# A decoder on one core: score banks, output layout and weight inspection in the self-attention stage

## The diff under test

In self-attention the scores have three PSUM banks instead of two, and the slots are written out one by one instead of in loops of four. Queries are taken with a stride of 8 for the maxima, so that a slot's 128 x 8 maxima are already in the order of a row when they are read partition by partition: GpSimd splits them and DMA writes the two rows from 128 partitions, with no turn on TensorE. The outputs leave undivided, feature-major, in five DMAs a slot, the sums apart; `stage_finish` spreads the reciprocals of the sums over the features with a selection product and multiplies on VectorE, where it had turned the outputs back. Stack loads are 8 DMAs a slot and no longer 12. GpSimd also fetches each of the 24 blocks of feed-forward weights during attention, one a slot, and marks in four operations which are whole; the feed-forward stage reads the mark ahead of its first chunk. Removed with this are `max_turn`, `out_turn`, `max_row`, `normalise`, `sum_low` and the check behind chunk 0, all in the listing above.

```diff
+            pool.memset(G.sel[:], 0.0).then_inc(zeroed, 1)
+            pool.wait_ge(zeroed, 3)
+            heads = G.sel[:].rearrange("h k (g d) -> h k g d", d=DH)
+            pool.affine_select(out=heads, in_=heads, compare_op=ALU.not_equal, fill=1.0, base=0,
+                               pattern=[[-8, 2], [-1, 8], [0, DH]], channel_multiplier=1).then_inc(zeroed, 1)
...
-        for place, part in enumerate(order):
+        for place, parts in places:
             row = base + place * DH
-            sp.dma_start(stack[row:row + DH].bitcast(F32), src[part, n.times(1)]).then_inc(ready, 16)
+            rows = (parts.stop - parts.start) * DH
+            sp.dma_start(stack[row:row + rows].bitcast(F32), src[parts, n]).then_inc(ready, 16)
...
+    STEPS = SLOTS * NKT
+    LEAD = NKT + NKT // 2
+    LAG = 1
+    SB = 3
     ROWS = PAIRED + 2
-    STACK_LOADS = 12
-    HALF = NKT // 2
-    STEP_O, STEP_M = 2, 4
+    Q_PLACES = ((0, slice(0, 1)), (1, slice(0, 2)))
+    K_PLACES = ((0, slice(0, 2)), (2, slice(0, 1)))
+    STACK_LOADS = 8
+    OUTS = 16 * 5
...
-        max_rows = sb("max_rows", [TPB, 4, 2, P], F32R)
+        max_parts = sb("max_parts", [P, 4, 2, TPB], F32R)
         out_raw = sb("out_raw", [P, 2, 2 * P], F32)
-        inv_sum = sb("inv_sum", [P, 2, 2, 4], F32)
         pm = psum("ps_max", [P, 2, 2 * CH], F32)
-        pscore = psum("ps_score", [P, 2, CH], F32)
+        pscore = psum("ps_score", [P, SB, CH], F32)
         po = psum("ps_out", [P, CH], F32)
-        pmisc = psum("ps_misc", [P, CH], F32)
...
             def rows(n):
-                r = n.ring()
-                sp.wait_ge(row_done, n.times(1, 1))
+                r = n % 4
+                sp.wait_ge(max_split, n + 1)
                 for part in range(2):
                     sp.dma_start(q_stack[PAIRED + part:PAIRED + part + 1, r, :].bitcast(F32),
-                                 max_rows[:, r, part, :].bitcast(F32)).then_inc(rows_in[r], 16)
+                                 max_parts[:, r, part, :].bitcast(F32)).then_inc(rows_in[r], 16)
...
+            def out(s):
+                b, h = s // HEADS, s % HEADS
+                p = h % 8 * DH
+                sp.wait_ge(out_read, s + 1)
+                sp.dma_start(G.sums[h:h + 1, b, :], out_raw[DH::VW, s % 2, :]).then_inc(out_filed[s % 2], 16)
+                for j in range(4):
+                    sp.dma_start(G.A_fm[p:p + DH, 2 * b + h // 8, j * 2 * P:(j + 1) * 2 * P],
+                                 out_raw[j * VW:j * VW + DH, s % 2, :]).then_inc(out_filed[s % 2], 16)
...
+            for s in range(SLOTS):
+                if s >= 1:
+                    out(s - 1)
+                if s + 1 < SLOTS:
+                    rows(s + 1)
+                if s + 4 < SLOTS:
+                    sp.wait_ge(score_made, 2 * NKT * (s + 1))
+                    load(s + 4)
+            out(SLOTS - 1)
+            for par in range(2):
+                sp.wait_ge(out_filed[par], OUTS * (SLOTS // 2))
...
+            def fetch(u):
+                n = unit_cols(u)
+                src = G.ffn_units[u] if u < UNITS - UNITS_D else G.ffn_w3[u - (UNITS - UNITS_D)]
+                pool.dma_start(G.w_raw[:, u % 2, 0:n], src).then_inc(weights_in[u % 2], 16)
+            def inspect(u):
+                n = unit_cols(u)
+                w = G.w_raw[:, u % 2, 0:n]
+                pool.wait_ge(weights_in[u % 2], 16 * (u // 2 + 1))
+                pool.tensor_copy(nearest[:, 0:n], w).then_inc(whole_step, 1)
+                pool.wait_ge(whole_step, 4 * u + 1)
+                pool.tensor_tensor(w, w, nearest[:, 0:n], ALU.subtract).then_inc(whole_step, 1)
+                pool.wait_ge(whole_step, 4 * u + 2)
+                pool.tensor_scalar(whole[:, 0:n], w, 0.0, None, ALU.is_equal).then_inc(whole_step, 1)
+                pool.wait_ge(whole_step, 4 * u + 3)
+                pool.tensor_tensor(G.all_whole[:, 0:n], G.all_whole[:, 0:n], whole[:, 0:n],
+                                   ALU.mult).then_inc(whole_step, 1)
+                pool.wait_ge(whole_step, 4 * u + 4)
+                if u + 2 < UNITS:
+                    fetch(u + 2)
             def copy_values(n):
-                if not n.known() or n.c >= 4:
-                    pool.wait_ge(pv_done, n.times(NKT, -3 * NKT))
-                pool.tensor_copy(values[:, n.ring(), :, 0:DH], G.V[:, n.times(1), :, :]).then_inc(values_in, 1)
-            run_slots(pool, 0, SLOTS - 1, 4, SLOTS - 1, copy_values)
+                if n >= 4:
+                    pool.wait_ge(pv_done, NKT * (n - 3))
+                pool.tensor_copy(values[:, n % 4, :, 0:DH], G.V[:, n, :, :]).then_inc(values_in, 1)
+            def split_max(n):
+                r = n % 4
+                pool.wait_ge(max_done, NKT * (n + 1))
+                pool.tensor_copy(max_parts[:, r, 0, :], neg_max[:, r, :]).then_inc(max_hi, 1)
+                pool.wait_ge(max_hi, n + 1)
+                pool.tensor_tensor(max_parts[:, r, 1, :], neg_max[:, r, :], max_parts[:, r, 0, :].bitcast(F32),
+                                   ALU.subtract).then_inc(max_split, 1)
+            for n in range(SLOTS):
+                split_max(n)
+                if n < UNITS:
+                    inspect(n)
+                if n >= 1 and n + 3 < SLOTS:
+                    copy_values(n + 3)
...
+                mm = pe.matmul(pm[:, u % 2, h * CH:(h + 1) * CH], q_stack[rows, r, m::TPB],
+                               k_stack[rows, r, h * CH:(h + 1) * CH], start=True, stop=True)
                 if h == 1:
                     mm.then_inc(max_made, 1)
...
+            def score(i, h):
+                s, t, g = i // NKT, i % NKT, 2 * i + h
+                r = s % 4
+                if g >= SB:
+                    pe.wait_ge(exp_done, g - SB + 1)
+                pe.matmul(pscore[:, g % SB, :], k_stack[0:ROWS, r, t * P:(t + 1) * P],
+                          q_stack[0:ROWS, r, h * CH:(h + 1) * CH], start=True, stop=True).then_inc(score_made, 1)
...
+            for i in range(STEPS):
+                for h in range(2):
+                    score(i, h)
+                    if i + LEAD < STEPS:
+                        max_half(i + LEAD, h)
+                if i >= LAG:
+                    pv(i - LAG)
+            for i in range(STEPS - LAG, STEPS):
+                pv(i)
...
+                act.wait_ge(pv_done, NKT * (s + 1))
+                if s >= 2:
+                    act.wait_ge(out_filed[s % 2], OUTS * (s // 2))
+                act.activation(out_raw[:, s % 2, :], po[:, 0:2 * P], ACT.Copy).then_inc(out_read, 1)
+            for i in range(STEPS):
+                for h in range(2):
+                    g = 2 * i + h
+                    act.wait_ge(score_made, g + 1)
+                    if h == 0 and i >= EB:
+                        act.wait_ge(pv_done, i - EB + 1)
+                    act.activation(probs[:, i % EB, h * CH:(h + 1) * CH], pscore[:, g % SB, :], ACT.Exp).then_inc(exp_done, 1)
+                    if i % NKT == LAG - 1 and h == 0 and i >= NKT:
+                        read_out(i // NKT - 1)
...
+            for u in range(STEPS):
...
+            for par in range(2):
+                dve.wait_ge(out_filed[par], OUTS * (HEADS // 2))
+            dve.reciprocal(G.sums[:, 0, :], G.sums[:, 0, :]).then_inc(G.inverted, 1)
...
+                if resonance:
+                    pe.wait_ge(G.inverted, 1 if c < 2 else c)
+                    for k in range(2):
+                        if c >= 1:
+                            pe.wait_ge(turn_read, 2 * c - 1 + k)
+                        pe.matmul(ps_t[:, k, :], G.sel[:, k, :], G.sums[:, c // 2, c % 2 * CH:(c % 2 + 1) * CH],
+                                  start=True, stop=True).then_inc(turned, 1)
+                    return
...
-                if i < CHUNKS and not memory:
+                if i < CHUNKS and source == "heads":
...
+            def divide(c):
+                for k in range(2):
+                    dve.wait_ge(turned, 2 * c + k + 1)
+                    dve.tensor_tensor(G.AT[:, k, c * CH:(c + 1) * CH], ps_t[:, k, :],
+                                      G.A_fm[:, c // 2 * 2 + k, c % 2 * CH:(c % 2 + 1) * CH],
+                                      ALU.mult).then_inc(turn_read, 1)
+            if resonance:
+                for c in range(2, CHUNKS):
+                    half = G.sums[:, 1, c % 2 * CH:(c % 2 + 1) * CH]
+                    dve.reciprocal(half, half).then_inc(G.inverted, 1)
             for i in range(CHUNKS + 1):
+                if resonance and i < CHUNKS:
+                    divide(i)
...
-            chunk(0, True)
             pe.wait_ge(exact_col, 1)
             pe.transpose(pp[0:1, 0, 0:P], exact[:], G.ident[:]).then_inc(exact_row, 1)
             pe.wait_ge(exact_done, 1)
             all_exact = pe.value_load(exact_i[0:1, 0:1], min_val=0, max_val=1)
             with pe.If(all_exact == 1):
+                chunk(0, False)
                 with pe.Fori(1, CHUNKS) as c:
```

(181 more changed lines are left out.)

11 lines of the change are left out of this document (5 added, 6 removed).

## The program it belongs to

```python
q = split_heads(holo_linear(x, basis_q, phase_q, amp_q))      # k and v alike
attn = jnp.einsum('bhqd,bhkd->bhqk', q, k) * scale
attn = jax.nn.softmax(attn, axis=-1)
out = jnp.einsum('bhqk,bhkd->bhqd', attn, v)
out = out.transpose(0, 2, 1, 3).reshape(Bsz, Ls, C)
return holo_linear(out, basis_o, phase_o, amp_o)
...
h = jax.nn.silu(_tlin(x, w1_w, w1_s)) * _tlin(x, w2_w, w2_s)  # 256 -> 1024
h = jax.nn.gelu(_tlin(h, h1_w, h1_s), approximate=False)      # 1024 -> 1024
h = jax.nn.gelu(_tlin(h, h2_w, h2_s), approximate=False)
return _tlin(h, w3_w, w3_s)                                   # 1024 -> 256
```

## Baseline

| what | value |
|---|---|
| profiled execution, its time / its span | 1624.98 us / 1623.3 us |
| PE, DVE, ACT, POOL busy share of the span | 81%, 64%, 54%, 13% |
| mean granted TensorE clock | 0.889 |
| self-attention, first and last score product | 88.2 us, 464.1 us |
| stage behind it, first turn | 467.95 us |
| DVE in a slot beside the maxima: reciprocal, quotient, rounded row, its rest | 0.20, 0.29, 0.27, 0.28 us |
| first product of feed-forward chunk 0 / of chunk 1 | 688.93 us / 816.66 us |
| POOL's copy of one slot's values | 0.29 us |

### Profiler output for the unedited kernel

How to read it: one execution, slowest core, us unless ns; L and a number is a source line. 1 busy time by engine, 2 the same in 40 slices (tenths; PEclk the granted TensorE clock), 3 DMA queues, 4 the chain that set the end, 5 groups by cost and what they waited for, 6 DMA issues and landing times. The chain is left out here.

```text
span 1623.3 us, 25868 instructions
## 1 busy us (share of the span) xinstructions
PE 1311.9 (81%) x7901; PEld 776.8 (48%) x7901; DVE 1039.4 (64%) x2076; ACT 877.8 (54%) x1483; POOL 210.2 (13%) x354
## 2 busy tenths in 40 slices
PE   5689999999997277699989999979425578874885
PEld 1324444444344033588878788854114233343663
DVE  3368999999937276633365666627988567744547
ACT  3347777777755166566565757526512335643232
POOL 0000000000000011020020202033560100022400
PEclk9559999999998599799999999989767779986997
DMA  9412222223102320133334534300000421104001
GB/s 346 153 39 75 64 75 62 78 61 77 40 1 74 89 73 33 40 106 102 90 118 123 161 118 158 127 2 1 0 0 1 117 66 53 45 14 144 10 1 65
DMA packets 74938, 121.80 MB, mean 75 GB/s; under 512 B 23627, under 2 KB 44012, under 8 KB 74356
## 3 DMA queue, kind: packets, MB, share of 16 engines
q1 hardware_dynamic: 74484, 119.89, 24.4%
q0 software_dynamic: 384, 1.05, 0.2%
HBM read 100.11 MB, written 20.34 MB: 74 GB/s over the span
## 5 line engine op out<-in xcount | busy, mean ns | idle before, releaser
L705 DVE TENSOR_REDUCE a_neg_max<-a_ps_max 128x1 f32<-128x1024 f32 x256 | 307.7, 1222 | 63.7 <-PE a_ps_max L602 52.6
L689 ACT ACTIVATE a_probs<-a_ps_score 128x512 f32<-128x512 f32 x512 | 277.9, 595 | 116.2 <-PE a_ps_score L619 112.8
L1609 PE MATMUL f_ps_h<-f_h_hi,f_w_hi 128*128 128x512 f32 x640 | 252.4, 394 | 8.8 <-DVE f_w_lo L1600 4.4
L1609 PE MATMUL f_ps_h<-f_h_lo,f_w_hi 128*128 128x512 f32 x640 | 250.9, 392 | 0.0
L619 PE MATMUL a_ps_score<-a_q_stack,a_k_stack 50*128 50x512 f32 x512 | 222.8, 485 | 5.8 <-DMA a_q_stack<-a_max_rows 5.6
L602 PE MATMUL a_ps_max<-a_k_stack,a_q_stack 48*128 48x512 f32 x512 | 218.2, 494 | 9.5 <-DMA a_k_stack<-k_parts 8.1
L630 PE MATMUL a_ps_out<-a_probs,a_values 128*32 128x256 f32 x2048 | 168.9, 402 | 0.4 <-ACT a_probs L689 0.4
L619 PEld LDWEIGHTS a_ps_score<-a_q_stack,a_k_stack 50*128 50x128 f32 x512 | 91.1, 190 | 130.6 <-ACT a_probs L689 113.1
L1600 DVE TENSOR_TENSOR f_w_lo<-w_raw,f_w_hi 128x1024 fp32r<-128x1024 f32 (+1 forms) x96 | 111.7, 1165 | 51.9 <-ACT f_w_hi L1595 51.8
L1609 PEld LDWEIGHTS f_ps_h<-f_h_hi,f_w_hi 128*128 128x128 f32 x640 | 121.3, 190 | 38.2 <-DVE f_w_lo L1600 4.8
L1609 PEld LDWEIGHTS f_ps_h<-f_h_lo,f_w_hi 128*128 128x128 f32 x640 | 121.3, 190 | 24.9
(11 more groups left out here) (335 smaller groups left out, 2210.0 us busy)
## 6 DMA issues: line engine op xcount, KB each, us to landing
w_raw<-in_ffn_units SPq DMA_DIRECT2D x80, 512.0 KB, 3.3
a_q_stack<-q_parts SPq DMA_DIRECT2D x192, 64.0 KB, 2.2
a_k_stack<-k_parts SPq DMA_DIRECT2D x192, 64.0 KB, 2.2
qx_parts<-p_split_parts SPq DMA_DIRECT2D x32, 192.0 KB, 2.4
q_parts<-ps_split_parts SPq DMA_DIRECT2D x8, 512.0 KB
k_parts<-ps_split_parts SPq DMA_DIRECT2D x8, 512.0 KB
w_raw<-in_ffn_w SPq DMA_DIRECT2D x16, 256.0 KB, 2.6
wmat<-in_wmat SPq DMA_DIRECT2D x1, 3584.0 KB, 15.2
```

What stands on the lines that cost most here:

```text
L689: act.activation(probs[:, e, h * CH:(h + 1) * CH], pscore[:, h, :], ACT.Exp).then_inc(exp_done, 1)
L705: dve.tensor_reduce(neg_max[:, n.ring(), m:m + 1], pm[:, m % 2, :], AX_X, ALU.max, negate=True).then_inc(max_done, 1)
L1609: mm = pe.matmul(out, w[:, slot, wcols], x, start=(first and n == 0), stop=(last and n == len(pairs) - 1))
```

## Forecast, written ahead of the run

Attention slots were taken as bound by DVE's reductions coupled with PE steps, and by POOL's inspection in 24 slots. From 1619.9 us, minus 20 (attention), minus 43 (feed-forward chunk 0), plus 9 (stage behind attention): 1566 us, range 1538 to 1594.

## On the chip

Change in run time: +10.2%.

The changed kernel takes 1790.0 us (median of 4 runs, 1766.9 to 1803.43) where the kernel before took 1618.01 us in the same comparison: ratio 1.1016, 95% interval 1.0909 to 1.1123. The forecast was 1566 us (1538 to 1594). The changed kernel is slower by about a tenth, and the profiled execution (1766.9 us) has a span of 1764.8 us against 1623.3 us.

A forecast was written before the change was run, and what follows sets the result against it.

The forecast's parts named there:

- A slot of 10.3 us at full clock: Self-attention, one head: eight DVE reductions (about 10.0 us) coupled with PE steps of about 1.25 us, down from 11.48 us.
- The 20 us to be gained in attention: Self-attention: gain taken as 20 us, not the 37 of 32 quick slots, because POOL inspects weights in 24 slots.
- GpSimd at about 11 us a slot: Self-attention, 24 slots: inspection, values' copy, split and load's issue on POOL take about 11 us, near the old slot.
- The strongest way to slower: Self-attention: POOL's chain of split, inspection and next split takes 14 us in 24 slots, giving 1637 us; slower had chance 0.05.
- The first of the four feed-forward chunks, 43 us saved by two products instead of three: Feed-forward chunk 0: two products save about 45 us, the check delays its start by 1 to 2; net 43 us.
- The stage behind attention, 9 us longer by the prediction: Stage after self-attention: DVE gets eight products of 0.7 us and reciprocals, and waits for last outputs by DMA: about 9 us.

## Review

### Why the prediction was wrong

**The main cause of the 172 us lost** is the merging of the stack loads, to which the prediction gave no term at all. It counted what the change did to the engines and left the loads out as a smaller count of the same transfers. As written, a merged load is 2 parts by 16 rows by 1024 columns, and it is spread over two of the 16 DMA engines instead of all. Put alone into the kernel before, the merging makes it 1838.5 us from 1621.4. With the loads of the changed kernel split again into 12 and nothing else changed, 1790 comes down to 1612.0. With the leading dimensions of the merged loads exchanged, so that each is 16 rows by 2 parts, the kernel takes 1592.4; its parts land in other rows, so this shows the time and is not a kernel to use.

The Trainium skill has the rule for it (DMA: Bandwidth & Descriptors, section Why a DMA increments its semaphore by 16 and not by 1): the number of engines is the largest one up to 16 that divides the slowest dimension of both sides that isn't 1. By that rule, source 2 and destination 32 give 2 engines, 16 and 32 give 16. The runs agree: a busy share of one to two tenths of the engines with 2 outermost, bursts of most of them with 16, and 178 and 198 us between the medians. That it is two fits the semaphore updates in the changed kernel's trace: the four loads of a slot that are not merged account for 64 of its 76, which leaves three for a merged load, two engines and one for the rest of the count. The trace does not name the engines.

**How slow loads became lost time.** The rows of maxima are two small DMAs issued on the same queue, each with 16 updates of its semaphore. With the merged loads about, they landed up to 13.7 us after issue, against 3.6 at most with the loads split. Of their 32 updates in the slot that starts at 323.18 us, 28 came by 315.70 us and the last four, which fits two for each DMA, only at 322.55 to 323.13 us: the parts on two engines waited behind stack loads. An estimate says why these two do not catch up: the four merged loads of a slot are 128 packets of 4 KB, a packet took 0.17 us (the median from 313.5 to 321.8 us), and two at a time that is 11 us, about as long as a slot at full clock. PE stood still up to 6.7 us in mid-stage and 20.7 us ahead of the first score, and after such waits its clock fell to half. In the changed kernel a slot mostly took 17 to 17.5 us (rows issued at 332.82 and 350.31 us), against 11.4 at full clock. The prediction had no term for the clock either.

**A slot of 10.3 us at full clock**, where it had been 11.48, was expected from a third score bank and from taking four small operations off DVE, and was wrong even with sound loads. With the loads split, a slot at full clock took 11.4 us, as much as before: 84 reductions in 120 us in both, here the kernel before from 240 to 360 us.

```profile
L705 DVE TENSOR_REDUCE a_neg_max<-a_ps_max 128x1 f32<-128x1024 f32 x84 | 101.0, 1222 | 9.6 <-PE a_ps_max L602 5.2 <-DVE a_max_rows L714 2.5
```

DVE's four small operations did leave it, but the queries with a stride of 8 make a weight load of the maxima take 0.32 us instead of 0.18, and a step of PE 1.37 us where 1.25 had been assumed. With the loads split and the queries taken without the stride (each query then has another one's maximum subtracted) the slot fell to 11.0 us, not to 10.3, and 0.7 us of it was PE waiting for the rows of maxima (7.8 us in 120). The prediction had read the new access pattern as free, and had no wait for the rows. It also took the third score bank to end the scores' wait for exponentials. With the loads split, the weight loads of the scores still waited 105.8 us for them, where the kernel before had 113.1:

```profile
L666 PEld LDWEIGHTS a_ps_score<-a_q_stack,a_k_stack 50*128 50x128 f32 x512 | 83.3, 203 | 128.4 <-ACT a_probs L711 105.8
```

How much of the slot that wait costs no run shows.

**The 20 us to be gained in attention** came out as a loss even without the merged loads: with the loads split, attention from first score to last output took 397.2 us against 378.0. About 50 us of it ran at half clock, at 17.5 us a slot instead of 11.4, which by these rows costs some 17 to 19 us; the rest is even. That is most of why 1612.0 us is still 46 us above the forecast: 39 us are attention, a loss of 19 where a gain of 20 was taken.

**GpSimd at about 11 us a slot**, for the inspection of weights and its other work, was too high. Measured, the cast took 1.03 us, the subtraction 2.13 (2.7 assumed), the test for whole numbers 2.78 (up to 3.3), the product 2.12 (2.7), the issue 0.60, the values' copy 0.29, the split 0.39: 9.3 us. It did not set the pace: with the loads split it was busy for 129 of 160 us (160 to 320 us, at full clock), and it stood idle ahead of the splits of the maxima in 11 slots for 27.2 us in all (240 to 360 us). Leaving fetch and inspection out of the changed kernel gave 1770.6 against 1790 us, with intervals that overlap; no run leaves them out with the loads split. The strongest way to slower that the prediction named, 14 us a slot on GpSimd, is therefore not what happened, and its 1637 us is far from the 1790 measured.

**The first of the four feed-forward chunks, 43 us saved by two products instead of three**, was right: 44.8 us from the first product to the next stage, and 2.2 us given back ahead of it (the reading of the mark delays the start, by 1 to 2 us in the prediction).

**The stage behind attention, 9 us longer by the prediction**, was 17.6 us longer in the changed kernel and 12.5 with the loads split. Two reciprocals of 16x512 took 3.3 us each on DVE, right ahead of the first product of outputs. The prediction named them and gave them no duration:

```profile
638.69 6.55 DVE L1477 RECIPROCAL sums<-sums 16x512 f32<-16x512 f32 x2 [14.34 <-PEq L518]
645.17 1.21 DVE L1470 TENSOR_TENSOR AT<-end_ps_turn,A 128x512 f32<-128x512 f32 x2
```

This is the changed kernel's DVE timeline: 6.55 us for both reciprocals, then the first products.

### What to carry to other kernels

Fewer DMAs are not cheaper by themselves: look at the leading dimension of both sides of each access pattern before merging, and put one of 16 outermost where the layout allows it, or leave the loads split: here 12 split loads were faster than 8 merged as written. Then compare the busy share of the DMA engines in the stretch, which tells few engines from many at once. Where a short DMA feeds TensorE and shares its queue with bulk loads, price its latest landing, not its median; one late row costs its wait and can cost the clock for the slots behind it. And when a change swaps an order of access for an operation, cost the access too.

### What the runs showed of the hardware

- A weight load of 48x128 in fp32r with its columns 8 elements apart took 0.32 us, and 0.185 us with them side by side.
- DVE's reciprocal took 3.31 us on 16x512 and 6.53 us on 16x1024, where a product on 128x512 took 0.69 us and a reciprocal of 128x8 took 0.20 us. That fits a price by the columns of a partition, at about 6.3 ns each (the difference of the first two over 512).
- The granted clock fell from 1.00 to 0.50 after a wait of PE of 6.7 us, but with the loads split also after waits of 0.73 and 0.28 us close together (ending at 411.11 and 413.63 us), and without the stride after one of 1.19 us. With the loads split it then stood at 0.50 from 415 to 464 us, though PE was busy all the time.
- A load with 2 as its leading dimension gave 3 semaphore updates where one with 16 gave 16. Behind such loads two small DMAs of 16 updates each had 28 of the 32 in time and the last four 7 us late.
